# First quad's score maxima started during the opening, and attention's order of work written out per period

## What was changed

It has three parts. (1) 13 of quad 0's 20 maxima items (`AHEAD`) are computed in the opening's block: TensorE writes them into the four banks `pq` of the projections, used as two slots, in six packets placed behind the kernel sums 2 to 7, and VectorE reduces them after its other work of the opening. The tensors `part` and `part2` are made outside the attention phase for that. (2) The ring of attention is a written list, `PERIOD`, of what stands behind each of the 27 score steps: maxima (`S`), values (`V`), maxima transposes (`MAXT`) and output transposes (`O0`, `O1`), with the quad relative to the current one. Ahead of the first score step stand the other 7 items of quad 0, quad 0's transpose behind two items of quad 1, and items 0 to 6 of quad 1 in all. Against the computed order, for the values of chunks 0 to 9 the steps were 6, 8, 10, 14, 16, 18, 21, 24, 26 and 2 of the next quad, and are 5, 9, 11, 13, 16, 18, 22, 24, 26 and 2; `O0` was behind step 15 and is behind 14, `O1` was behind 7 and is behind 4. (3) ScalarE's copy of the second output half of the quad before stands behind the exponential of step 2 instead of step 3.

```diff
--- before.py
+++ after.py
@@ -147,6 +147,9 @@
         qk_out, v_out = sem("qk_out"), sem("v_out")
         rope_done, hi_done, r1_done, mid_done, lo_done = sem("rope_done"), sem("hi_done"), sem("r1_done"), sem("mid_done"), sem("lo_done")
         s4 = s4_parameter_parts(nc, w, d, m, ctx, pm, px, spare)
+
+        f_ready, f_free = sem("f_ready"), sem("f_free")
+        slot = [pq[:, 2 * k:2 * k + 2, :] for k in range(2)]
         with nc.Block() as block:
             @block.sync
             def _(sp):
@@ -333,6 +336,9 @@
                         gates()
                     if s == 6:
                         s4.coefficients(dve)
+                for n in range(AHEAD):
+                    dve.wait_ge(f_ready, n + 1)
+                    maximum(nc, w, 0, n, slot[n % 2]).then_inc(f_free, 1)
 
             @block.scalar
             def _(act):
@@ -436,6 +442,16 @@
                     out = pm[0:NB, 0:cols.stop - cols.start]
                     nc.tensor.matmul(out, csS[:, l, :], wm[:, l, cols], start=True, stop=True).then_inc(rows_ps, 1)
 
+                def maxima(first, last):
+
+                    for n in range(first, last):
+                        if n == 0:
+                            pe.wait_ge(qk_out, 4 * NS)
+                            pe.wait_ge(w.qk_in[0], 12 * 16)
+                            pe.wait_ge(cst_in, 16 * 10)
+                        after(pe, f_free, n - 1)
+                        row_scores(nc, w, 0, n, slot[n % 2]).then_inc(f_ready, 1)
+
                 pe.wait_ge(id_in, 16)
                 s4.coefficient_columns(pe)
                 pe.wait_ge(silu_done, 1)
@@ -460,7 +476,7 @@
                     if s == 4:
                         pe.wait_ge(rows_out, 3)
                         s4.weights(pe)
-                    s4.tensor(pe, s)
+                    s4.tensor(pe, s, maxima)
 
 
 CHUNKS = [
@@ -507,34 +523,65 @@
 NS = len(SITEMS)
 MAXT, O0, O1 = "max", "o0", "o1"
 
-
-def place_of(t, n):
-
-    k = NS * t + n
-    return int(max(1.35 * k - 36, 1.08 * (k - 23)) // 1)
-
-
-def _ring():
-
-    before = [("s", 0, n) for n in range(NS)] + [("s", 1, 0), ("s", 1, 1), (MAXT, 0, 0), ("s", 1, 2)]
-    out = {(t, m): [] for t in range(NQUAD + 1) for m in range(NTI)}
-    for t in range(1, NQUAD):
-        for n in range(3 if t == 1 else 0, NS):
-            at = place_of(t, n)
-            out[at // NTI, at % NTI].append(("s", t, n))
-        at = place_of(t, NS - 1) + 3
-        out[at // NTI, at % NTI].append((MAXT, t, 0))
-    for t in range(NQUAD):
-        out[t, 15].append((O0, t, 0))
-        out[t + 1, 7].append((O1, t, 1))
-    return before, out
-
-
-BEFORE, RING = _ring()
+AHEAD = 13
+
+
+def row_scores(nc, w, t, n, out):
+
+    i, c0, wd, heads = SITEMS[n]
+    qk = w.qk[t % 4]
+    diag = c0 + wd == (i + 1) * P
+    for at, x in enumerate(heads):
+        for s in range(2):
+            lo = 64 * s
+            ins = nc.tensor.matmul(out[:, s, at * wd:(at + 1) * wd], qk[lo:lo + KR, 0, x, i * P:(i + 1) * P],
+                                   qk[lo:lo + KR, 1, x, c0:c0 + wd], start=True, stop=not diag,
+                                   skip_group_check=True, tile_position=(lo, 0))
+        for u in range(2 * diag):
+
+            for s in range(2):
+                lo = 64 * s
+                ins = nc.tensor.matmul(out[:, s, (at + 1) * wd - P + 64 * u:(at + 1) * wd], w.half[lo:lo + 64, 0, u, :],
+                                       w.half[lo:lo + 64, 1, u, 64 * u:], start=False, stop=u == 1,
+                                       skip_group_check=True, tile_position=(lo, 0))
+    return ins
+
+
+def maximum(nc, w, t, n, scores):
+
+    i, c0, wd, heads = SITEMS[n]
+    src = scores[:, :, 0:len(heads) * wd].rearrange("p s (x k) -> p s x k", k=wd)
+    to = w.part2[t % 2][:, :, i - 4] if c0 else w.part[t % 2][:, :, i]
+    to = to.rearrange("p (s x) -> p s x", s=2)[:, :, heads[0]:heads[-1] + 1]
+    return nc.vector.tensor_reduce(to, src, AX.X, ALU.max, negate=True)
+
+
+S, V = "s", "v"
+
+
+
+PERIOD = [
+    [], [(S, 1, 7)], [(V, -1, 9)], [(S, 1, 8)], [(O1, -1, 1), (S, 1, 9)], [(V, 0, 0)], [(S, 1, 10)], [(S, 1, 11)],
+    [], [(S, 1, 12), (V, 0, 1)], [(S, 1, 13)], [(V, 0, 2), (S, 1, 14)], [], [(S, 1, 15), (V, 0, 3), (S, 1, 16)],
+    [(O0, 0, 0)], [], [(S, 1, 17), (V, 0, 4), (S, 1, 18)], [], [(S, 1, 19), (V, 0, 5)], [(S, 2, 0)], [(S, 2, 1)],
+    [(MAXT, 1, 0)], [(V, 0, 6)], [(S, 2, 2)], [(S, 2, 3), (V, 0, 7)], [(S, 2, 4)], [(S, 2, 5), (V, 0, 8), (S, 2, 6)],
+]
+assert len(PERIOD) == NTI
+FIRST = AHEAD
+
+BEFORE = [(S, 0, n) for n in range(FIRST, NS)] + [(S, 1, n) for step in PERIOD for k, q, n in step if k == S and q == 2]
+BEFORE.insert(NS - FIRST + 2, (MAXT, 0, 0))
+
+
+def behind(t, m):
+
+    return [(k, t + q, n) for k, q, n in PERIOD[m] if t + q < NQUAD and (t + q >= 0 if k in (V, O0, O1) else t + q > 0)]
+
+
 MAX_AT = {}
 _n = 0
-for _it in BEFORE + [it for t in range(NQUAD + 1) for m in range(NTI) for it in RING[t, m]]:
-    _n += 1
+for _it in BEFORE + [it for t in range(NQUAD + 1) for m in range(NTI) for it in behind(t, m)]:
+    _n += _it[0] != V
     if _it[0] == MAXT:
         MAX_AT[_it[1]] = _n
 
@@ -578,8 +625,7 @@
         vs = [sb(f"vs{p}", [P, TPB, HQ, 32]) for p in range(2)]
         prob = sb("prob", [P, 4 * HQ, ST])
         osb = [sb(f"osb{p}", [P, ST]) for p in range(2)]
-        part = [sb(f"part{p}", [P, HQ, TPB]) for p in range(2)]
-        part2 = [sb(f"part2{p}", [P, HQ, TPB // 2]) for p in range(2)]
+        part, part2 = w.part, w.part2
         mrow = [sb(f"mrow{p}", [HQ * TPB, 2, P], BF16) for p in range(2)]
         rec = [sb(f"rec{p}", [P, 4, HQ]) for p in range(2)]
         gated_bias = sb("gated_bias", [P, NB, C])
@@ -714,25 +760,10 @@
                     used[0] += 1
 
                 def s_item(t, n):
-                    i, c0, wd, heads = SITEMS[n]
-                    if n == 0:
+                    if n == (AHEAD if t == 0 else 0):
                         pe.wait_ge(qk_in[t % 4], LOADED * (t // 4 + 1))
                     out = acquire()
...
-                    filled(ins)
+                    filled(row_scores(nc, w, t, n, out))
 
                 def max_item(t):
                     pe.wait_ge(part_done, t + 1)
@@ -748,10 +779,12 @@
 
                 def ring(items):
                     for kind, t, n in items:
-                        if kind == "s":
+                        if kind == S:
                             s_item(t, n)
                         elif kind == MAXT:
                             max_item(t)
+                        elif kind == V:
+                            values(t, n)
                         else:
                             o_item(t, n)
 
@@ -790,22 +823,15 @@
                                                    stop=c in HALF_END, skip_group_check=True, tile_position=(0, 32 * h))
                     ins.then_inc(pv_done, 1)
 
-                def after_item(t, m):
-                    for c in range(NCH):
-                        at = NTI * t + m - LAST[c] - (4 if c in OPENING else 3)
-                        if at % NTI == 0 and 0 <= at // NTI < NQUAD:
-                            values(at // NTI, c)
-                    ring(RING[t, m])
-
                 ring(BEFORE)
                 pe.wait_ge(w.ones_in, 8 * 16)
                 for t in range(NQUAD):
                     pe.wait_ge(m_in[t % 4], ROWS * (t // 4 + 1))
                     for m in range(NTI):
                         scores(t, m)
-                        after_item(t, m)
+                        ring(behind(t, m))
                 for m in range(NTI):
-                    after_item(NQUAD, m)
+                    ring(behind(NQUAD, m))
 
             @block.scalar
             def _(act):
@@ -825,7 +851,7 @@
                         at = PBUF[c] * HQ + u
                         nc.scalar.activation(prob[:, at:at + len(units), 0:n], slot_of(t, m)[:, :, 0:n], ACT.Exp,
                                              scale=float(HD) ** -0.5).then_inc(exp_done, 1)
-                        if m == 3 and t > 0:
+                        if m == 2 and t > 0:
                             o_copy(t - 1, 1)
                         if m == 11:
                             o_copy(t, 0)
@@ -844,11 +870,7 @@
                     used[0] += 1
 
                 def s_item(t, n):
-                    i, c0, wd, heads = SITEMS[n]
-                    src = ready()[:, :, 0:len(heads) * wd].rearrange("p s (x k) -> p s x k", k=wd)
-                    to = part2[t % 2][:, :, i - 4] if c0 else part[t % 2][:, :, i]
-                    to = to.rearrange("p (s x) -> p s x", s=2)[:, :, heads[0]:heads[-1] + 1]
-                    freed(nc.vector.tensor_reduce(to, src, AX.X, ALU.max, negate=True))
+                    freed(maximum(nc, w, t, n, ready()))
                     if n == NS - 1:
                         dve.wait_ge(s_free, used[0])
                         both = part[t % 2][:, :, 4:8]
@@ -870,17 +892,17 @@
 
```

(14 more changed lines are left out.)

## The program it belongs to

```python
# layer 0, attention: B, T, C = 4, 1024, 128; H, D = 16, 8
h = _layernorm(x, axis=-1) * (1 + ca) + sa
qkv = h @ W_attn + b_attn
q, k, v = (split_heads(t) for t in jnp.split(qkv, 3, axis=-1))
q = apply_p_rope(q, positions, D)
k = apply_p_rope(k, positions, D)
attn = jnp.einsum('bhqd,bhkd->bhqk', q, k) / scale
attn = jnp.where(causal_mask, attn, jnp.finfo(attn.dtype).min)
attn = jax.nn.softmax(attn, axis=-1)
y = jnp.einsum('bhqk,bhkd->bhqd', attn, v)
...
# layer 1: the S4 kernel, whose powers and sums are made in the opening
K = jnp.exp(dtA[:, :, None] * jnp.arange(Lseq, dtype=jnp.float32))
Ceff = Cc * (jnp.exp(dtA) - 1.0) / A
k = 2.0 * jnp.einsum('hn,hnl->hl', Ceff, K).real
```

## Where the time went without the edit

| | us |
|---|---|
| median of 3 runs | 1253.46 (1246.03 to 1256.65) |
| profiled execution, its own time | 1245.36 |
| its span in the trace | 1244.0 |
| PE busy | 943.1 (76%) |
| DVE busy | 845.2 (68%) |
| ACT busy | 688.7 (55%) |
| POOL busy | 439.9 (35%) |
| mean granted TensorE clock | 0.874 |

### Profiler output for the unedited kernel

The page is one execution under the profiler, slowest core; times in us unless marked ns, Lnnn a source line. Parts: engine busy times, 40 slices in busy tenths (PEclk is TensorE's granted clock), DMA queues, the critical chain, the costliest instruction groups (busy, mean ns, idle before and its releaser), DMA issues. The chain is left out here.

```text
span 1244.0 us, 26935 instructions
## 1 busy us (share of the span) xinstructions
PE 943.1 (76%) x9014; PEld 612.0 (49%) x9014; DVE 845.2 (68%) x2093; ACT 688.7 (55%) x1475; POOL 439.9 (35%) x510
## 2 busy tenths in 40 slices
PE   4563689899988999987477969881756664999990
PEld 2232233333333333324355658881655464999990
DVE  6893888888888888834865246656772888544435
ACT  3684167777777777775244447771601233666660
POOL 5718012223321112120275417770000047676440
PEclk9795599999999999999577989995877856999995
DMA  8135002111111100000212113328552242232217
GB/s 211 68 112 208 27 20 76 37 35 37 51 48 41 36 27 28 2 2 1 62 61 61 44 50 94 96 84 267 147 137 87 80 125 79 75 102 79 66 53 207
DMA packets 116286, 97.16 MB, mean 78 GB/s; under 512 B 15437, under 2 KB 102568, under 8 KB 116152
## 3 DMA queue, kind: packets, MB, share of 16 engines
q1 hardware_dynamic: 101976, 75.30, 21.1%
q0 software_dynamic: 8704, 17.97, 4.2%
q10 hardware_dynamic: 5472, 2.17, 0.6%
HBM read 60.18 MB, written 34.95 MB: 76 GB/s over the span
## 5 line engine op out<-in xcount | busy, mean ns | idle before, releaser
L851 DVE TENSOR_REDUCE part<-sps 128x2 f32<-128x1024 f32 (+2 forms) x320 | 341.6, 1113 | 70.8 <-PE sps L732 48.6
L826 ACT ACTIVATE prob<-tpa 128x1024 f32<-128x1024 f32 (+1 forms) x208 | 193.0, 928 | 74.6 <-PE tpa L768 71.6
L658 POOL TENSOR_SCALAR_AFFINE_SELECT prob<-prob 128x512 f32<-128x512 f32 x128 | 79.7, 634 | 352.6 <-ACT prob L826 352.6
L1597 POOL DMA_INDIRECT yk<-yo,place x144 | 146.7, 1019 | 116.7 <-ACT yo L1626 93.5
L826 ACT ACTIVATE prob<-tpb 128x512 f32<-128x512 f32 (+1 forms) x224 | 128.4, 573 | 62.1 <-PE tpb L768 62.0
L788 PE MATMUL ops<-prob,vs 128*32 128x512 f32 (+3 forms) x1536 | 157.9, 498 | 1.5 <-POOL prob L658 1.5
L725 PE MATMUL sps<-qk 48*128 48x512 bf16 (+3 forms) x768 | 135.8, 344 | 24.4 <-DVE part L851 21.4
L1194 POOL DMA_INDIRECT xg<-h,slot x128 | 124.4, 972 | 83.3 <-DVE slot L1321 45.8
L1713 PE MATMUL banks<-xT,y 128*128 128x128 f32 x864 | 110.0, 278 | 1.7 <-ACT y L1611 1.5
L1652 DVE COPY place<-xt 128x1 uint32<-128x1 uint32 x144 | 22.0, 153 | 125.6 <-ACT esg L1620 83.2
L1713 PEld LDWEIGHTS banks<-xT,y 128*128 128x128 f32 x864 | 103.9, 194 | 2.7 <-issue 2.6
(11 more groups left out here) (339 smaller groups left out, 1814.0 us busy)
## 6 DMA issues: line engine op xcount, KB each, us to landing
xt<-xg SPq DMA_DIRECT2D x144, 65.0 KB
qk<-term SPq DMA_DIRECT2D x24, 256.0 KB, 2.7
qk<-qk SPq DMA_DIRECT2D x64, 96.0 KB
arena<-kpad SPq DMA_DIRECT2D x6, 1024.0 KB, 12.3
powers<-powr SPq DMA_DIRECT2D x8, 516.0 KB, 3.9
powr<-powers SPq DMA_DIRECT2D x4, 1032.0 KB, 8.3
qk<-qk SPq DMA_DIRECT2D x64, 64.0 KB
h<-yk SPq DMA_DIRECT2D x16, 256.0 KB, 5.0
```

The source lines that it names most:

```text
L658: nc.gpsimd.affine_select(out=blk, in_=blk, pattern=[[0, HQ], [1, P]], compare_op=ALU.is_ge, fill=0.0, base=0, channel_multiplier=-1).then ...
L826: nc.scalar.activation(prob[:, at:at + len(units), 0:n], slot_of(t, m)[:, :, 0:n], ACT.Exp, scale=float(HD) ** -0.5).then_inc(exp_done, 1)
L851: freed(nc.vector.tensor_reduce(to, src, AX.X, ALU.max, negate=True))
L1597: nc.gpsimd.indirect_dma_start(out=d.yk, out_offset=bass.IndirectOffsetOnAxis(ap=place[:, u:u + 1], axis=0), in_=yo[u][:], in_offset=None) ...
```

## Forecast, written ahead of the run

The prediction took VectorE and TensorE together to pace attention, behind a prologue only VectorE fills. It summed 14 to 17 us less for the early maxima, 1 us back, and 3 us for the order, to 1237 us, range 1222 to 1251.

## Measured

Run time went down by 3.5%.

The kernel after takes 1210.70 us (median of 4 runs, 1206.22 to 1213.93) where the kernel before takes 1255.06 us (4 runs, 1246.03 to 1257.58): a ratio of 0.9645, 95% interval 0.9609 to 0.9682. That is 44.4 us less; 1237 was forecast. The two profiled executions took 1245.36 and 1208.42 us, with spans of 1244.0 and 1207.1 us, so the traces show 36.9 us of it: the profiled execution of before is faster than each of its four runs.

A forecast was written before the change was run, and what follows sets the result against it.

The forecast's parts named there:

- The bound: Attention: VectorE and TensorE pace it together, busy 34.5 and 36.6 us in a 40 us stretch; ScalarE has room.
- The order's term: Attention's score steps: the written order spreads values and maxima more evenly, 0.2 us less per period, 3 us over 15.
- either sign is possible: Attention's periods: the written order's 0.2 us per period might turn out a gain or a loss.
- The maxima in the opening: Prologue and quad 0's steps: 13 maxima moved into VectorE's idle stretch give 14 to 17 us less, 1 us back.
- 0 to 2 us were allowed for: Opening's end: only the last packet of maxima, behind the last kernel sum, can push it, 0 to 2 us more.
- its own terms, 13 and 2 to 4: Prologue about 13 us shorter with 13 fewer maxima; quad 0's steps, 20 maxima instead of about 24, another 2 to 4.
- The forecast's further 2 to 4 us: Quad 0's steps: 20 maxima instead of about 24 save 2 to 4 us where VectorE bounds them.
- The way to the other side: Attention: earlier output copy and steps with two maxima stall 1.7 us in each of 16 periods, giving 1266 us.

## Afterwards

### Why the forecast of 1237 us was wrong

**The main cause of the 44.4 us is the written order of attention's steps.** Alone, without the maxima in the opening, it took the kernel from 1254.84 to 1218.15 us, 36.7 us. One quad's period fell from 26.31 to 24.32 us, with the same work in it: TensorE's idle time in 160 us of attention went from 14.8 to 5.0 us. The trace of this run has 32.1 us less between the first and the last score step: 6.7 in the first quad's steps, which carry 20 maxima instead of 24, and 25.4 in those of the other fifteen quads. The rest of the 36.7 is a difference of medians that no kept trace shows. The smallest edit that undoes almost all of the shorter period is one to the order inside a step. TensorE and VectorE share two PSUM slots and take their items in a fixed order. The product with the values occupies TensorE for 0.85 to 1.07 us and gives VectorE nothing. The computed order put it ahead of the step's maxima; the written one fills a slot first, or puts the values between two maxima. In the kernel before, values in front, then the row scores, then the maximum that waited 0.70 us for them (start us, duration us):

```profile
325.68 1.06 PE L788 MATMUL ops<-prob,vs 128*32 128x512 f32 x8
...
326.90 0.38 PE L725 MATMUL sps<-qk 48*128 48x512 bf16 x2
...
327.41 1.23 DVE L851 TENSOR_REDUCE part<-sps 128x2 f32<-128x1024 f32 x1 [0.70 <-PE sps L732]
```

With only this order inside the step undone, in six steps, and every item left in its step, the kernel took 1234.22 us, the period went back to 26.22 us, and VectorE's waits for TensorE's scores in 160 us went from 7.5 us to 19.5, as many as before the change (19.4).

The Trainium skill, "PSUM — Partial Sum Buffer", Engine vs sequencer instructions, says that the queues of ScalarE, VectorE and GpSimd are strict first-in-first-out and that matmuls start and complete in program order. By that rule, the trace agrees: with the values put back in front, the next row scores started only at the end of 0.85 us of values, while VectorE waited 0.40 us.

Point by point:

- *The bound.* The prediction had VectorE and TensorE pacing attention together, and the rows had it right: VectorE was kept waiting 36.8 us for TensorE in one group between 180 and 540 us.
- *The order's term: the step that failed.* The prediction set 0.2 us a period on the written order, 3 us in all, "but either sign is possible". It measured 2.0 us in a steady period, 25.1 us over the fifteen quads behind the first, and the written list as a whole took 36.7 us off the medians. That the forecast counted on a gain here at all was right, but its reason, work spread more evenly, names no gap that the order would close. The prediction had the two numbers that bound the term. It put VectorE's idle time at 2.5 us in a period, which is near what one group waits (36.8 us in 360, 2.7 in a period); all of VectorE is idle 5.5 of 40 us, or 3.6 us in a period. And TensorE is busy 36.6 of 40 us, which leaves TensorE 0.085 of 26.3 us, or 2.2 us, for 16 periods some 35 us, where the fifteen quads gave 25.1. It took a small share without reading what stood in front of each gap. A list written out for one period, which changes who stands ahead of whom in the steps with values, is aimed at just those gaps; comparing the two orders step by step with the timeline shows the values ahead of the scores that VectorE waits for, as in the rows above.
- *The maxima in the opening.* Mechanism right: VectorE's idle time between 100 and 120 us took them, and the opening's end did not move (attention's first matmul at 121.17 us in both, where 0 to 2 us were allowed for). The size was off: 14 to 17 us less was forecast (its own terms, 13 and 2 to 4, make 15 to 17), and with the opening's part alone the kernel took 1247.56 us, 7.3 us less (ratio 0.9930, 0.9895 to 0.9965). In that run the row stores are issued 12.3 us earlier (133.45 for 145.73), close to the forecast 13, but the first score step only 8.8 us earlier (140.73 for 149.49), behind a wait of 8.33 us for them. They stood in the DMA queue behind a load of the third quad, whose issue starts at 125.05 us. That is 3.5 us lost in a queue that the prediction had not looked at, because before the change the stores came 21 us after the load's start. In the kernel with both parts, putting the load behind the stores moved the first score step from 140.19 to 135.60 us. The kernel then took 1205.45 us for 1210.70, but the intervals of the two ratios overlap and the two traced spans differ by 0.4 us, so a shorter kernel is not shown. The forecast's further 2 to 4 us in the first quad's own steps, from 20 maxima there instead of 24, did come, and more: those steps went from 31.5 to 25.1 us, 4.4 beyond the 2.0 that a steady period gained. They hang on the written list and not on the maxima in the opening. With the opening's part alone, 24 stayed there, the steps took 32.0 us, and later quads were 8.2 us ahead at every store, no more than the 8.8 us at the first score step.
- *The way to the other side.* The prediction feared 1.7 us of new stall in each period from the earlier copy of the output and from steps with two maxima. Neither cost that. With the copy and the two output transposes put back at their old steps the kernel was slower, 1224.74 us, and TensorE waited in front of the output transpose for a slot, 5.1 us in 160.

**The places depend on each other.** With the maxima put back at their computed steps, and behind the values of their step, the kernel took 1237.60 us; with the output transposes and the copy alone put back, 1224.74 us; with the values put back as well, 1259.94 us, 12.4 us more than with the whole computed order back and the 13 maxima in the opening (1247.56). In the kernel with values and outputs put back, TensorE's values for 1.06 us and a maxima pair with a transpose behind it made VectorE wait 1.38 us and TensorE 0.85 us within the same steps. The losses do not add up (14.0 us for the outputs, 23.5 for the order inside six steps, 49.2 for values and outputs), and half of a good order can be worse than the old one. How much each single step's swap gives, and what the maxima's steps give with the order inside the steps kept, was not tried.

The delay behind the load stands in the traces by itself. In the kernel after, with the row stores behind the load, the first score step started 15.3 us after the load's first issue, and the queue's traffic ended between 138 and 139 us, about 1 us ahead of the step. With the row stores ahead of the load and the operand's rows of ones behind it, the step started 15.0 us after that issue, at 150.10 us, and the traffic ended between 149 and 150. With neither behind it TensorE's wait was 0.30 us. The Trainium skill, "DMA: Bandwidth & Descriptors", Queues, rings and completion order, says that each DMA engine consumes the descriptors of a ring in ring order. By that rule, the trace agrees: the stores of 4 KB, issued 8.4 us after the start of a load of 12 DMAs, let TensorE go on only when its traffic had ended. It recurs further on at a smaller price: at 190.97 us in the kernel after, a score step waits 1.25 us for row stores issued at 185.58, with two loads issued from 163.70 us ahead of them and the queue still at 53 GB/s.

### What to carry to other kernels

Where two in-order engines hand a pair of buffers back and forth and both are about nine tenths busy, the idle tenth is worth pricing as a whole (idle per period times periods), and then by what stands ahead of each gap: long work that feeds nobody should start only when the partner has a full buffer in hand. Judge such an order as a whole period, since undoing values and outputs alone cost more than undoing all of it. When work is pulled forward, follow its result to the consumer, through the DMA queue as well: what stood ahead in that queue may have been harmless only because the store came late.

### What the runs showed of the hardware that was not expected

TensorE's granted clock fell to the lower level within attention in some profiled executions. With the opening's part alone it was at full clock from 160 to 540 us, and then, in the last score steps:

```profile
540.00:550.00 10.00, 8.13 (x45) 2.06 (x45) 0.55 (x2) 6.18 (x10) 2.99 (x5) 0.72 0.01 2
550.00:560.00 10.00, 8.87 (x47) 2.19 (x43) 0.41 (x2) 5.95 (x8) 0.00 (x0) 0.50 0.00 0
```

Columns as above, the clock third from the end; 0.50 is 1.2 GHz. TensorE's high busy share in these rows is that of work at the low clock. Ahead of the fall it had been thinner, as single microseconds show:

```profile
543.00:544.00 1.00, 0.32 (x3) 0.11 (x3) 0.00 (x0) 1.00 (x3) 0.11 (x1) 1.00 0.00 0
544.00:545.00 1.00, 0.47 (x8) 0.15 (x6) 0.00 (x0) 1.00 (x3) 0.00 (x0) 0.72 0.00 0
545.00:546.00 1.00, 1.00 (x9) 0.17 (x8) 0.00 (x0) 0.58 (x2) 0.63 (x1) 0.50 0.00 0
```

With the row stores issued ahead of the load and the rows of ones behind it, the fall came in the middle of attention, behind 1.83 us in which TensorE waited for the third quad's row stores:

```profile
200.00:201.00 1.00, 0.08 (x2) 0.00 (x0) 1.00 (x2) 0.00 (x0) 0.32 (x1) 1.00 0.57 179
...
203.00:204.00 1.00, 1.00 (x6) 0.30 (x9) 0.82 (x1) 1.00 (x2) 0.00 (x0) 0.50 0.20 82
```

With the load issued last, the same wait was 1.30 us and the clock was at 0.50 from 188 to 191 us behind it. The kernel after waited 1.25 us at that place and kept its clock at 1.00, so the fall does not come in every execution. That such a wait is what lets the clock fall is not shown by a run that changes it alone. The execution with the opening's part alone reached its last score step only 1.9 us before the kernel before did (568.1 for 570.0), although its stores had been 8.2 us ahead up to there, so its dip took about 6 us, an estimate from these two differences. The kernels before and after had none between 170 and 500 us. Periods read from the undisturbed middle of attention were therefore a steadier measure of the order than the end of the phase.
